# A window-attention block: statistics of the second layernorm taken in the attention loop, rstd of all units at once between the phases, two output banks in the MLP

## The edit

The output projection gets a 49th column, the row sums of its weights, so each unit's projection yields the sum of its output channels. From it and the first layernorm's stored `nmean`, VectorE derives the negated mean of the new residual. GpSimd centres, ScalarE squares and VectorE reduces the unit one and two steps later; sums of squares of all units are kept. The attention phase runs two more steps. At the border, var, a square root on ScalarE, a reciprocal and one Newton step are done for units 0 to 7 and then for 8 to 63. The MLP phase keeps only centring and scaling, with two buffers `mxn`; its output alternates between banks 7 and 6.

```diff
+YW = C + 1
+EARLY = 8
-        nmean = sb("nmean", [PT, CH], f32)
+        nmean = sb("nmean", [PT, UNITS, CH], f32)
+        nmean2 = sb("nmean2", [PT, UNITS, CH], f32)
+        sqsum2 = sb("sqsum2", [PT, UNITS, CH], f32)
...
+        def of_unit(table, u):
+            return table[:, bass.ds(u, 1), :].rearrange("p u c -> p (u c)")
+        def spread(column):
+            return column.unsqueeze(2).to_broadcast([PT, CH, C])
...
-            for t in range(UNITS - 4, UNITS + 3):
+            for t in range(UNITS - 4, UNITS + 5):
# GpSimd, attention, behind low(t - 1, 2)
+                if exists(t - 4):
+                    pool.wait_ge(s_xres, done(t - 4))
+                    wait(pool, s_sq2, done(t - 5))
+                    nc.gpsimd.tensor_tensor(xc2[:, :, :], x_of(t - 4), spread(of_unit(nmean2, t - 4)), ALU.add).then_inc(s_xc2, 1)
# ScalarE, attention, between the copy to OT and exp(t - 2, 6)
+                if exists(t - 5):
+                    act.wait_ge(s_xc2, done(t - 5))
+                    wait(act, s_sqsum2, done(t - 6))
+                    nc.scalar.activation(sq2[:, :, :], xc2[:, :, :], ACT.Square).then_inc(s_sq2, 1)
# TensorE, attention
-                        nc.tensor.matmul(dst, tok, wh[:, WP:WP + C], start=True, stop=False)
-                        i = nc.tensor.matmul(dst, tok, wl[:, WP:WP + C], start=False, stop=True)
+                        nc.tensor.matmul(dst, tok, wh[:, WP:WP + YW], start=True, stop=False)
+                        i = nc.tensor.matmul(dst, tok, wl[:, WP:WP + YW], start=False, stop=True)
# VectorE, attention, between rmax(4) and normalize(0)
+                if exists(t - 5):
+                    dve.wait_ge(s_sq2, done(t - 5))
+                    nc.vector.tensor_reduce(of_unit(sqsum2, t - 5), sq2[:, :, :], AX.X, ALU.add).then_inc(s_sqsum2, 1)
# VectorE, attention, behind m16
+                    nc.vector.scalar_tensor_tensor(of_unit(nmean2, t - 3), y[:, :, C], -1.0 / (SO * SWT * C), of_unit(nmean, t - 3),
+                                                   ALU.mult, ALU.add)
# VectorE, weights
+                link(nc.vector.tensor_reduce(wpsum[:, :], w32[:, WP:WP + C], AX.X, ALU.add))
+                link(nc.vector.tensor_scalar(wh[:, WPS:WPS + 1], wpsum[:, :], SWT, None, ALU.mult))
+                link(nc.vector.scalar_tensor_tensor(wl[:, WPS:WPS + 1], wpsum[:, :], SWT, wh[:, WPS:WPS + 1],
+                                                    ALU.mult, ALU.subtract))
# border, ScalarE
+            for k, part in enumerate(parts):
+                act.wait_ge(s_var2, k + 1)
+                nc.scalar.activation(std2[:, part, :], var2[:, part, :], ACT.Sqrt).then_inc(s_std2, 1)
# border, VectorE, ahead of the memsets
+            for part in parts:
+                nc.vector.tensor_scalar(var2[:, part, :], sqsum2[:, part, :], 1.0 / C, EPS, ALU.mult, ALU.add).then_inc(s_var2, 1)
+            for k, part in enumerate(parts):
+                dve.wait_ge(s_std2, k + 1)
+                link(nc.vector.reciprocal(rstd2[:, part, :], std2[:, part, :]))
+                link(nc.vector.tensor_tensor(square2[:, part, :], rstd2[:, part, :], rstd2[:, part, :], ALU.mult))
+                link(nc.vector.scalar_tensor_tensor(square2[:, part, :], square2[:, part, :], -0.5, var2[:, part, :],
+                                                    ALU.mult, ALU.mult))
+                nc.vector.scalar_tensor_tensor(refined2[:, part, :], square2[:, part, :], 1.5, rstd2[:, part, :],
+                                               ALU.add, ALU.mult).then_inc(s_rstd2, 1)
# MLP, GpSimd
-                    ln_centre(pool, t + 4, par, n)
+                    nc.gpsimd.tensor_tensor(xc[par][:, :, :], x_of(u), spread(of_unit(nmean2, u)), ALU.add).then_inc(s_mxc, 1)
-                    ln_rsqrt(pool, n - 1)
-                    ln_scale(pool, 1 - par, n - 1)
+                    nc.gpsimd.tensor_tensor(mxn[1 - par][:, :, :], xc[1 - par][:, :, :], spread(of_unit(refined2, u)),
+                                            ALU.mult).then_inc(s_mxn, 1)
# MLP, ScalarE
-                if exists(t + 4):
-                    ln_square(act, par, n)
# MLP, TensorE
-                    wait(pe, s_yo, t - 1)
-                    y = banks[6][:, 0:CH * C]
+                    wait(pe, s_yo, t - 2)
+                    y = banks[7 - par][:, 0:CH * C]
# MLP, VectorE
-                if exists(t + 5):
-                    dve.wait_ge(s_xc, n)
-                    ln_sum(dve, t + 5, n + 1)
-                    ln_mean(dve, n + 1)
-                if exists(t + 4):
-                    ln_sum_squares(dve, n)
-                    dve.wait_ge(s_pow, n)
-                    ln_variance(dve, n)
```

More of the change, by code:

```diff
@@ L57 @@
 GW = HTOK + FULL - PT
+WPS = WCOLS
+YW = C + 1
+EARLY = 8
 def exists(u):
@@ L109, in swin_block_kernel @@
         xtok = sb("xtok", [PT, CH, FULL], f16)
-        wh = sb("wh", [HL, WCOLS], f16)
-        wl = sb("wl", [HL, WCOLS], f16)
+        wh = sb("wh", [HL, WCOLS + 1], f16)
+        wl = sb("wl", [HL, WCOLS + 1], f16)
         w2h = sb("w2h", [128, 3, C], f16)
@@ L175, in swin_block_kernel @@
         s_OT = sem("OT_ready")
+        s_xc2 = sem("residual_centred")
+        s_sq2 = sem("residual_squared")
+        s_sqsum2 = sem("residual_sums_of_squares_ready")
+        s_var2 = sem("residual_variance_ready")
+        s_std2 = sem("residual_deviation_ready")
+        s_newton = sem("refinement_chain")
+        s_rstd2 = sem("residual_rstd_ready")
+        s_mxc = sem("mlp_centred")
+        s_mxn = sem("mlp_normalized")
+        s_mhi = sem("mlp_x_high_ready")
+        s_mlo = sem("mlp_x_low_ready")
         s_pads = sem("mlp_pads_ready")
@@ L193, in ln_sum, with ln_mean_scalar @@
             nc.vector.tensor_reduce(ssum[:, :], x_of(u), AX.X, ALU.add).then_inc(s_sum, 1)
[L195 to L200, removed]
+        def ln_mean_scalar(act, u, n):
             act.wait_ge(s_sum, n)
-            nc.scalar.activation(nmean[:, :], ssum[:, :], ACT.Copy, scale=-1.0 / C).then_inc(s_mean, 1)
+            nc.scalar.activation(of_unit(nmean, u), ssum[:, :], ACT.Copy, scale=-1.0 / C).then_inc(s_mean, 1)
         def ln_centre(pool, u, par, n):
@@ L206, in ln_centre @@
             pool.wait_ge(s_mean, n)
-            nc.gpsimd.tensor_tensor(xc[par][:, :, :], x_of(u), nmean[:, :].unsqueeze(2).to_broadcast([PT, CH, C]),
+            nc.gpsimd.tensor_tensor(xc[par][:, :, :], x_of(u), spread(of_unit(nmean, u)),
                                     ALU.add).then_inc(s_xc, 1)
@@ L218, in ln_sum_squares @@
             nc.vector.tensor_reduce(sqsum[:, :], sq[:, :, :], AX.X, ALU.add).then_inc(s_sqsum, 1)
-        def ln_variance(dve, n):
-            dve.wait_ge(s_sqsum, n)
-            nc.vector.tensor_scalar(var[:, :], sqsum[:, :], 1.0 / C, EPS, ALU.mult, ALU.add).then_inc(s_var, 1)
         def ln_variance_scalar(act, n):
@@ L267, in swin_block_kernel @@
         w2f = sba("w2f", [128, 3, C], f32)
+        wpsum = sba("wpsum", [HL, 1], f32)
         rpb32 = sba("rpb32", [AP_, 2, COLS], f32)
@@ L295, in swin_block_kernel @@
         OT = sba("OT", [HL, TOK + FULL - PT], f16)
+        xc2 = sba("xc2", [PT, CH, C], f32)
+        sq2 = sba("sq2", [PT, CH, C], f32)
         def p_high(p):
@@ L484, in step @@
                 if exists(t + 3):
-                    ln_mean_scalar(act, t + 4)
+                    ln_mean_scalar(act, t + 3, t + 4)
                 if exists(t - 1):
@@ L572, in out_piece @@
                         tok = OT[:, c * PT:c * PT + FULL]
-                        dst = lin[:, c * C:(c + 1) * C]
-                        nc.tensor.matmul(dst, tok, wh[:, WP:WP + C], start=True, stop=False)
-                        i = nc.tensor.matmul(dst, tok, wl[:, WP:WP + C], start=False, stop=True)
+                        dst = lin[:, c * YW:(c + 1) * YW]
+                        nc.tensor.matmul(dst, tok, wh[:, WP:WP + YW], start=True, stop=False)
+                        i = nc.tensor.matmul(dst, tok, wl[:, WP:WP + YW], start=False, stop=True)
                     i.then_inc(s_out, 1)
@@ L844, in step @@
                     dve.wait_ge(s_out, done(t - 3))
-                    y = lin[0:PT, 0:CH * C].rearrange("p (c n) -> p c n", n=C)
-                    nc.vector.scalar_tensor_tensor(x_of(t - 3), y, 1.0 / (SO * SWT), x_of(t - 3),
+                    y = lin[0:PT, 0:CH * YW].rearrange("p (c n) -> p c n", n=YW)
+                    nc.vector.scalar_tensor_tensor(of_unit(nmean2, t - 3), y[:, :, C], -1.0 / (SO * SWT * C), of_unit(nmean, t - 3),
+                                                   ALU.mult, ALU.add)
+                    nc.vector.scalar_tensor_tensor(x_of(t - 3), y[:, :, 0:C], 1.0 / (SO * SWT), x_of(t - 3),
                                                    ALU.mult, ALU.add).then_inc(s_xres, 1)
@@ L909, in swin_block_kernel @@
         ybuf = [sb(f"ybuf{i}", [PT, CH * C], f32) for i in range(2)]
+        mxn = [sb(f"mxn{i}", [PT, CH, C], f32) for i in range(2)]
```

(57 more changed lines are left out.)

## What the kernel has to compute

```python
def _ln(x, g, b):
    m = jnp.mean(x, -1, keepdims=True)
    v = jnp.mean(jnp.square(x - m), -1, keepdims=True)
    return (x - m) / jnp.sqrt(v + EPS) * g + b
xn = _ln(x, norm1_g, norm1_b)
xw = windows(roll(xn, (-3, -3)))                       # (-1, 49, 48)
q, k, v = split_heads(xw @ qkv_w + qkv_b)              # 6 heads of 8
attn = softmax(q * 8 ** -0.5 @ k.T + rpb + MASK)
out = (attn @ v) @ proj_w + proj_b
x1 = x + roll(image(out), (3, 3))
h = _ln(x1, norm2_g, norm2_b)
h = gelu(h @ fc1_w + fc1_b)                            # 192 hidden
return x1 + h @ fc2_w + fc2_b
```

## Baseline

| what | value |
|---|---|
| time, median of 3 runs | 1101.79 us (1100.09 to 1103.23) |
| profiled execution: its own time, its span | 1103.58 us, 1101.8 us |
| attention phase; last residual add of it ends | 833.3 us |
| first GELU of the MLP phase | 853.8 us |
| busy share of the span: TensorE, VectorE, ScalarE, GpSimd | 86%, 83%, 70%, 74% |
| busy from 90 to 500 us: TensorE, VectorE, ScalarE, GpSimd | 389.81, 346.58, 332.97, 309.52 us of 410 |
| busy from 880 to 1075 us: TensorE, VectorE, ScalarE, GpSimd | 152.62, 184.93, 110.75, 164.50 us of 195 |
| in the attention phase, mean of one: square (L213), reduce of the squares (L218), centring (L207) | 473, 504, 750 ns |
| in the MLP phase, mean of one: power (L232), reduces (L193, L218), `nmean` (L197), `var` (L222) | 1515, 496, 496, 186, 171 ns |

### Profiler output for the unedited kernel

One profiled execution on the slowest core, in us unless ns is written; L12 is line 12 of the kernel. 1 busy time (PEld: TensorE's weight loads), 2 busy tenths in 40 slices (PEclk: granted clock), 3 DMA queues, 4 the chain that ended last, 5 costly groups with the idle time before them and its releaser, 6 DMA issues. The chain is left out here.

```text
span 1101.8 us, 45568 instructions
## 1 busy us (share of the span) xinstructions
PE 948.9 (86%) x16004; PEld 753.7 (68%) x16004; DVE 915.0 (83%) x2136; ACT 775.7 (70%) x1730; POOL 810.7 (74%) x971
## 2 busy tenths in 40 slices
PE   0489999999999999999999999999992877777777
PEld 0267878887888778788878887887871445554444
DVE  5678888888888888888888888888855999999997
ACT  0468887887788788878878887887852555555554
POOL 6257777777777777777777777777764888888884
PEclk9989999999999999999999999999995799999999
DMA  1022222222222222222222222222210333334333
GB/s 53 28 70 69 69 75 70 62 73 72 66 64 75 72 61 69 74 68 61 73 72 66 65 75 72 61 76 75 55 45 15 80 89 91 93 90 94 91 89 87
DMA packets 139237, 77.32 MB, mean 70 GB/s; under 512 B 105923, under 2 KB 138980, under 8 KB 139190
## 3 DMA queue, kind: packets, MB, share of 16 engines
q1 hardware_dynamic: 86966, 63.83, 21.9%
q10 hardware_dynamic: 52224, 12.85, 6.1%
HBM read 10.48 MB, written 9.63 MB: 18 GB/s over the span
## 5 line engine op out<-in xcount | busy, mean ns | idle before, releaser
L389 POOL TENSOR_TENSOR pl<-p 113x294 f16<-113x294 f32 x512 | 348.3, 692 | 47.1 <-ACT p L456 35.6
L232 POOL TENSOR_TENSOR rstd<-var,mhalf 112x7 f32<-112x7 f32 x128 | 193.1, 1509 | 94.6 <-ACT var L227 81.9
L456 ACT ACTIVATE p<-banks 113x294 f32<-113x294 f32 x512 | 214.8, 419 | 51.3 <-PE banks L631 41.0
L615 PE MATMUL banks<-Qh,KAg 128*128 128x147 f16 x2048 | 218.4, 228 | 0.0
L777 DVE TENSOR_REDUCE rowmax<-banks 113x12 f32<-113x588 f32 x256 | 192.6, 752 | 10.2 <-PE banks L598 8.7
L615 PEld LDWEIGHTS banks<-Qh,KAg 128*128 128x128 f16 x2048 | 167.1, 97 | 31.1
L631 PE MATMUL banks<-Vb,p 113*128 113x36 f16 x3072 | 175.5, 180 | 0.5 <-POOL pl L389 0.5
L584 PE MATMUL banks<-bs_h,idt 113*128 113x294 f16 x512 | 146.1, 293 | 30.8 <-DVE QAg L771 25.1
L631 PE MATMUL banks<-Vb,pl 113*128 113x36 f16 x1536 | 162.8, 180 | 0.0
L631 PEld LDWEIGHTS banks<-Vb,p 113*128 113x128 bf16 x3072 | 156.5, 97 | 0.7 <-POOL pl L389 0.7
L584 PE MATMUL banks<-bt_h,idt 113*128 113x294 f16 x512 | 148.5, 290 | 3.8 <-DMA Qh<-mT 3.8
(11 more groups left out here) (126 smaller groups left out, 2587.8 us busy)
## 6 DMA issues: line engine op xcount, KB each, us to landing
Qh<-QAB SPq DMA_DIRECT2D x192, 98.0 KB, 2.2
Vb<-Vn SPq DMA_DIRECT2D x256, 54.0 KB, 2.1
xres<-in_x SPq DMA_DIRECT2D x64, 147.0 KB, 2.2
KAh<-KA SPq DMA_DIRECT2D x192, 49.0 KB, 1.9
out_y<-ybuf SPq DMA_DIRECT2D x64, 147.0 KB, 2.0
Qh<-mT SPq DMA_DIRECT2D x128, 4.6 KB, 2.2
hT<-xtok ACTq DMA_TRANSPOSE x32, 2.8
hT<-htok ACTq DMA_TRANSPOSE x32, 2.8
```

Source lines behind the costliest of these rows:

```text
L232: nc.gpsimd.tensor_tensor(rstd[:, :], var[:, :], mhalf[:, :], ALU.pow).then_inc(s_pow, 1)
L389: nc.gpsimd.tensor_tensor(pl[p % 4][:, :, :, 0:N].rearrange("p a w n -> p (a w) n"), p32[p % 4][:, :, :, 0:N].rearrange("p a w n -> p (a w ...
L456: nc.scalar.activation(p32[p % 4][:, :, :, 0:N].rearrange("p a w n -> p w a n"), src, ACT.Exp, scale=1.0 / SB).then_inc(s_exp, 1)
L615: i = nc.tensor.matmul(bank[:, w * COLS:(w + 1) * COLS], KAg[upar][:, 2 * p + w, :, :].rearrange("p g n -> p (g n)"), Qh[upar][:, level, : ...
```

## Timing with the edit

Run time went down by 0.73%.

The changed kernel took 1093.42 us (median of 4 runs, 1091.39 to 1094.6) against 1101.67 us before (median of 4, with one run more than the table above): 8.25 us less, ratio 0.9927, 95% interval 0.9908 to 0.9945. The two profiled executions have spans of 1101.8 and 1092.5 us, a difference of 9.3 us, which can be laid out by three marks of the timelines.

A forecast was written before the change was run, and what follows sets the result against it. The prediction took the loop through ScalarE to bound the MLP phase and VectorE's stretch up to QAg the attention phase. Its sum was 1101.8 - 11.5 (MLP) + 9 (attention) - 2 (border) = about 1097 us, range 1078 to 1114 us.

The forecast's parts named there:

- The MLP phase: right in mechanism: MLP phase: with VectorE relieved, the split no longer waits behind the output add; 0.18 us less per unit, 11.5 us over 64.
- a loop through ScalarE: MLP phase: high part, first GELU, VectorE's split, low part, third GELU, DMA issue; one turn 3.49 us where VectorE was free.
- The attention phase: wrong in size: Attention phase: the added reduce and square were expected to cost 0.12 to 0.2 us per unit, about 9 us more.
- the square delays that high part, less the 0.28 us that ScalarE idles ahead of KM: Attention, ScalarE: the new 0.47 us square delays the high part of x, with 0.28 us of idle time taken off.
- The reduce: Attention, VectorE: the new 0.50 us reduce ahead of QAg is mostly swallowed by the 0.60 us wait for ScalarE's high part.
- the prediction's view that the rows up to `QAg`: Attention: TensorE waits 0.5 us per unit for QAg on VectorE, so VectorE's stretch up to QAg sets the period.
- The border: wrong in sign: Between attention and MLP: about 2 us less, from memsets no longer preceding sums and a shorter fill.
- paid for: Border: the added drain, about 2 us, and the unpriced rstd chain are offset by memsets not preceding sums and a shorter fill.
- The two wrong terms: Attention's new square and reduce, about 9 us more, and the border between the phases, about 2 us less.

## Looking back

### Why the prediction was right, and where two of its terms were wrong

**The cause.** The change makes the kernel 8.25 us faster because VectorE no longer computes sums, means and sums of squares in the MLP phase. With only those four small operations put back into the changed kernel, their results unread, it took 1101.13 us, 0.9993 of before. With only those four left out of the kernel before, and the waits that tie them to GpSimd, it took 1085.91 us, 16.4 us less. The change does not keep all of the 16.4 us: some 7.3 us go at the border between the phases. Another 1.4 us stand in the last residual add's time beside that run, which is no more than the scatter of that mark among kernels with the same attention phase (831.79 to 834.06 us).

**The MLP phase: right in mechanism, its size met partly by luck.** The prediction said that the phase runs in a loop through ScalarE (high part of x, first GELU, split on VectorE, low part, third GELU, the DMA's issue), that the split came 0.35 us late behind the output add in every second unit, and that ridding VectorE of this would give 0.18 us per unit, 11.5 us in all. The late turn became 0.35 us shorter, 4.190 to 3.844 us, just as said. But the other became 0.07 us longer, so the loop gave 0.285 us per two units, 0.14 per unit, about 9 us if it held for all 64. From the first GELU to the end the kernel took 248.0 us before and 236.55 after, 11.45 less; the rest came from terms that the prediction did not have:

- The steady loop gave 7.1 us, 6.8 of them over the 48 units measured.
- The first five units gave 1.3 us. From the first GELU to the sixth transposing DMA's issue it took 13.39 us before, 12.11 after, 12.32 with the reduces put back, and 13.31 in the kernel before without them, so the reduces hardly matter there. What goes with it is TensorE's granted clock: before, and in the kernel before without the reduces, it was 0.50 (the lower level, 1.2 GHz) for some 12 us behind the first GELU, and in the changed kernel it was 1.00 from 858 us on, 2 us behind it. With the power put back it rose only some 7 us behind, and the same stretch took 12.11 us as well, so that the clock is the cause is not shown.
- In six units behind the loop, where the steps are written out one by one, 1.9 us were gained, 0.7 of it in a single DMA issue that took 1.91 us before where the others take 1.23; no run isolates this.
- The second output bank gave 1.1 us behind the last DMA's issue, by the run with one bank.

With the reduces put back two units took 7.566 us and not 7.685, and only 5.0 of the 11.45 us came back; the time of before was reached because 2.4 us more went into the fill. What makes that last 0.12 us, perhaps VectorE's waits for GpSimd that the old code also had, was not tried by itself. The kernel before without the reduces and without those waits had the whole of the loop's gain (7.348 us).

**What was not the cause.** The power on GpSimd, 1.5 us per unit, put back: 1093.26 us, no change. One output bank in place of two: 1094.6 us, two units in 7.394 us, although TensorE again waited 34.8 us for the output add from 880 to 1070 us. The prediction had left both out of its sum.

**The attention phase: wrong in size.** The prediction put 9 us on the new square and reduce, 0.12 to 0.2 us per unit. The period went from 12.117 to 12.130 us, and the last residual add came 0.8 us later, which is within the scatter. The step that was mis-sized was "the square delays that high part, less the 0.28 us that ScalarE idles ahead of KM". The square is printed with 0.47 us but occupies 0.37, since the next instruction starts before it ends, and the slot ahead of `KM` (an operation of ScalarE that the high part of x comes behind) was wider than the 0.28 us that is printed as idle: the exponential before it led to `KM` in 0.70 us before and leads to it in 0.33 after. Square and slot are both 0.37 us. The Trainium skill, "ScalarE: Activation LUTs", section "What ACT_TABLE_LOAD costs", says that activations back to back overlap by about 93 ns; here it is 0.10 us, and the trace agrees. From the first `KM` to the high part ScalarE took 5.25 us in both kernels. The reduce, 0.41 us, fell into VectorE's wait of 0.60 us, as said. That the room was nearly used up is shown by doubling: a second square cost 0.26 us per unit (1108.04 us in all), a second reduce 0.066 us per unit (1099.77 us), one run each. So, as estimates from these two runs, ScalarE's row ahead of the high part had about 0.1 us of room left (0.37 less 0.26) and VectorE's about 0.3 (0.41 less 0.066), and TensorE, for all its 95% of busy time, hides no more than that. This bears out the prediction's view that the rows up to `QAg`, which TensorE waits for (0.5 us per unit in all these kernels), hold the period; which of them holds it in the changed kernel itself is argued and not shown.

**The border: wrong in sign.** The prediction expected 2 us less, since memsets would no longer precede the sums and the fill would be shorter. From the last residual add to the first GELU it became 1.35 us more, 22.34 against 20.99. The step that failed is that the rstd chain was called "paid for" without a price. On VectorE the drain (2.8 us from the start of the last residual add) and the chain (7.6 us, 4.9 of them for units 8 to 63) now stand in one row ahead of the memsets (5.6 us), which start 10.7 us behind the last residual add and not 0.9. Against these 9.8 us, the first unit's layernorm behind the memsets is gone (6.2 us), and the way from the first low part to the first GELU is 2.15 us shorter (6.04 against 8.19). The shorter fill paid for most of it, not for all. Only units 0 to 7 were needed at first: the first high part was done at 840.86 us, and its low part began at 849.91, behind the chain of units 8 to 63 and the memsets. Putting it ahead of them was not tried. The two wrong terms, +9 for +0.8 and -2 for +1.35, partly cancel; the sum, 1097 us, missed the measured 1093.42 by 4 us.

The kernel's first use of the square root needs a table on ScalarE: 1.28 us at 836.69, beside VectorE's `var` and ahead of the first reciprocal. GELU's table takes another 1.28 us later (854.66), as it did before (852.49). The Trainium skill, "ScalarE activation tables: per-element evaluation and per-set limits", section "What a function is on this engine", gives 1283 ns for such a switch; the trace agrees.

### What to carry to other kernels

In a loop that goes back and forth between two engines, an operation hurts if it makes the engine late for its turn, not by how long it is: 1.35 us per unit of small VectorE operations were worth 8 to 16 us of the kernel's time, a 1.5 us power per unit on the neighbour nothing. To find room for new work on a pipelined engine, take the distance between instruction starts and compare it with the distance when nothing waits; the printed idle time is too small by the overlap. Batching small statistics at a phase border moves them from a place where they may be hidden to one where no engine hides them: count that row, with the drain and the memsets, as its own term.

### What the runs showed of the hardware

- VectorE's reciprocal took 2.59 us for 392 columns, the multiply-and-add forms beside it on the same shape 0.57 us: 6.6 ns against 1.5 ns per column. On 56 columns they took 0.50 and 0.22 us, so 336 columns more cost 2.09 and 0.35 us. The Trainium skill, "VectorE: DVE Perf Modes", section "First, the fixed hardware budget", says that the reciprocal is an iterative divide with a repeat count of 8; the trace shows a ratio of 4.5 for the whole instruction and 6.0 for the added columns.
- The split of 448 columns at 1002.14 us took 0.82 us while GpSimd's scaling ran from 1001.70 to 1002.48, and 0.62 us where GpSimd was idle. The mean of these splits from 880 to 1070 us rose from 621 ns before to 724 after, although GpSimd had less to do: with VectorE prompt, every second one now starts while the scaling runs, where before it started at the scaling's very end. The Trainium skill, "SBUF — State Buffer", section "SBUF: two separate sides", describes a port pair that one of these two engines takes exclusively for a whole instruction, where VectorE's has two inputs in on-chip memory and GpSimd's reads there; the longer split agrees with it. But with the power put back, 51 splits that started while GpSimd's power ran took 0.63 us, not delayed, which a lock for a whole instruction does not explain. No run here isolates it.
